# Latent attention: normalisation of the probabilities on GpSimd instead of ScalarE, in a pipeline one step deeper

**Profiler page.** One profiled execution on the slowest core, in us unless ns is written; L12 is line 12 of the kernel. 1 busy time (PEld: TensorE's weight loads), 2 busy tenths in 40 slices (PEclk: granted clock), 3 DMA queues, 4 the chain that ended last, 5 costly groups with the idle time before them and its releaser, 6 DMA issues. The chain is left out here.

```text
span 707.7 us, 13181 instructions
## 1 busy us (share of the span) xinstructions
PE 593.9 (84%) x3766; PEld 526.4 (74%) x3766; DVE 494.3 (70%) x1549; ACT 446.5 (63%) x1240; POOL 361.4 (51%) x309
## 2 busy tenths in 40 slices
PE   3766799999999987689899879798858988899896
PEld 3655698888888886478788757686746878788886
DVE  5665987877777775495565556938665743899996
ACT  3625688888888886676556445404244951799995
POOL 0315245455664650065668665514356875676753
PEclk9668999999999999699999998989989999899999
DMA  8133234224222121444767841100109990023000
GB/s 294 63 137 119 68 94 132 87 90 130 89 83 87 31 99 60 141 128 145 265 202 244 271 128 43 38 16 23 31 1 275 119 156 2 1 46 61 17 16 17
DMA packets 45878, 71.56 MB, mean 101 GB/s; under 512 B 4336, under 2 KB 34928, under 8 KB 45296
## 3 DMA queue, kind: packets, MB, share of 16 engines
q1 hardware_dynamic: 44272, 66.53, 33.1%
q0 software_dynamic: 1536, 4.20, 1.8%
HBM read 51.04 MB, written 15.47 MB: 94 GB/s over the span
## 5 line engine op out<-in xcount | busy, mean ns | idle before, releaser
L1293 POOL TENSOR_TENSOR rw2l<-raw,rw2h 128x1024 fp32r<-128x1024 f32 x23 | 57.9, 2519 | 77.9 <-ACT rw2h L1212 77.8
L1835 POOL TENSOR_TENSOR pn<-ex,rs 128x384 f32<-128x384 f32 x64 | 53.0, 829 | 39.7 <-DVE rs L1770 39.6
L871 POOL TENSOR_TENSOR qt<-qt,bt 64x512 f32<-64x512 f32 x32 | 41.2, 1287 | 53.1 <-DMA bt<-st 51.8
L874 POOL TENSOR_TENSOR ql<-qt,qh 128x512 fp32r<-128x512 f32 x32 | 41.2, 1287 | 48.5 <-ACT qh L821 48.5
L182 PE MATMUL o_ps<-wvh,cxh 128*128 128x256 f32 x128 | 40.9, 319 | 22.0 <-DVE cxl L705 21.7
L182 PEld LDWEIGHTS o_ps<-wvh,cxh 128*128 128x128 f32 x128 | 24.3, 190 | 30.7 <-DVE cxl L705 30.7
L1212 ACT CAST rw2h<-raw 128x1024 fp32r<-128x1024 f32 x23 | 24.1, 1049 | 33.9 <-PE rd_ps L184 25.5
L1720 ACT ACTIVATE ex<-sm,nm 128x256 f32<-128x256 f32 x64 | 33.0, 516 | 16.5 <-DVE nm L1765 16.2
L710 DVE TENSOR_TENSOR ptl<-t_ps,pth 128x384 fp32r<-128x384 f32 x64 | 35.6, 557 | 11.1 <-ACT pth L786 9.3
L1658 PE MATMUL t_ps<-ident,pn 128*128 128x128 f32 x192 | 32.8, 280 | 8.4 <-DVE ptl L1775 7.8
L770 ACT ACTIVATE sm<-sm,least 128x128 f32<-128x128 f32 x64 | 25.7, 402 | 20.8 <-DVE least L686 20.4
(11 more groups left out here) (327 smaller groups left out, 2525.5 us busy)
## 6 DMA issues: line engine op xcount, KB each, us to landing
raw<-in_w SPq DMA_DIRECT2D x23, 512.0 KB, 3.9
raw<-in_w SPq DMA_DIRECT2D x8, 1024.0 KB, 5.3
pk<-in_pairs SPq DMA_DIRECT2D x8, 832.0 KB, 4.6
bt<-st SPq DMA_DIRECT2D x64, 64.0 KB, 2.0
qs<-heads SPq DMA_DIRECT2D x6, 512.0 KB, 17.6
kz<-heads SPq DMA_DIRECT2D x24, 128.0 KB, 11.4
expert_rows<-zero SPq DMA_DIRECT2D x1, 2944.0 KB, 16.9
xg<-expert_rows SPq DMA_DIRECT2D x23, 128.0 KB, 2.9
```

Source lines behind the costliest of these rows:

```text
L871: nc.gpsimd.tensor_add(qt[a % 2][rows, :], qt[a % 2][rows, :], bt[b % 2][rows, :]).then_inc(q_added, 1)
L874: nc.gpsimd.tensor_sub(ql[p % 2][:, j, c * CH:(c + 1) * CH], qt[a % 2][:], qh[p % 2][:, j, c * CH:(c + 1) * CH]).then_inc(q_lo, 1)
L1293: nc.gpsimd.tensor_sub(w2l[i % 3][:], raw2[i % 3][:], w2h[i % 2][:]).then_inc(w2_lo, 1)
L1835: nc.gpsimd.tensor_mul(pn[u % 3][:].rearrange("p (i c) -> p i c", c=P), ex[u % 4][:, 0:LIVE].rearrange("p (i c) -> p i c", c=P), rs[u % 4] ...
```

**Old kernel.**

| what | value |
|---|---|
| median of 3 runs | 712.27 us (710.33 to 715.72) |
| the profiled execution's own time | 709.54 us |
| its span in the trace | 707.7 us |
| busy over the span: PE, PEld, DVE, ACT, POOL | 84%, 74%, 70%, 63%, 51% |
| granted TensorE clock, mean | 0.936 (1.00 in each stretch from 100 to 260 us) |
| normalising writes on ScalarE (L779, L780), starts of the second | 62.4 to 277.4 us, so 215.0 / 63 = 3.41 us a step |
| one normalisation on ScalarE, start of L779 to end of L780 | 202.87 to 203.68 us |
| busy in 180 to 220 us (40 us): PE, DVE, ACT, POOL | 37.57, 31.71, 33.61, 23.33 us |
| foldings on TensorE: start to the next product's start | 201.72 to 202.62 us, 205.16 to 205.93 us |
| rotary part on GpSimd (L855), early half expert (L882), scatter (L889) | 0.75, 2.39, 0.99 us each |

**Reference program.**

```python
q = rmsnorm(hidden_states @ q_a_w.T, q_a_ln_w) @ q_b_w.T
q_nope, q_pe = (q[..., :NOPE], q[..., NOPE:])
kv = rmsnorm(ckv, kv_a_ln_w) @ kv_b_w.T
k_nope, v = (kv[..., :NOPE], kv[..., NOPE:])
q_pe = q_pe * cos + rotate_half(q_pe) * sin
k_pe = k_pe * cos + rotate_half(k_pe) * sin
scores = jnp.einsum('bhqd,bhkd->bhqk', query, key_s) * SCALE
scores = jnp.where(causal[None, None], scores, -jnp.inf)
probs = jax.nn.softmax(scores.astype(jnp.float32), axis=-1).astype(query.dtype)
attn = jnp.einsum('bhqk,bhkd->bhqd', probs, v)
return attn.transpose(0, 2, 1, 3).reshape(B, S, H * VD) @ o_w.T
```

**Change tried.**

`norm` leaves ScalarE and becomes one GpSimd instruction over 128x384 with the reciprocals broadcast from a three-column `rs`; a second small reciprocal fills the third column. `turn`, `context` and `output` come one step later for a unit, and `STEPS` is one longer. On VectorE the reciprocals move behind `probs_lo` and `context_lo`; on ScalarE `exp` moves to the front of a step. GpSimd's program is written by steps, with `norm` first. `qt` has four buffers instead of two and `wvh`, `wvl` two instead of three; the folding of value and output weights moves from auxiliary slot 1 to slot 4.

```diff
@@ -495,11 +495,11 @@
         spare = (E - SPARE) * KD * 2 * INTER
         wqh = [L.within(f"wqh{i}", [P, 2, 2 * P], F32R, spare + 4 * P * i) for i in range(2)]
         wql = [L.within(f"wql{i}", [P, 2, 2 * P], F32R, spare + 4 * P * (2 + i)) for i in range(2)]
-        qt = [L.within(f"qt{i}", [P, CH], F32, spare + 16 * P + CH * i) for i in range(2)]
-
-        st = [L.within(f"st{i}", [P, CH], F32, spare + 16 * P + CH * (2 + i)) for i in range(2)]
-        wvh = [L.sb(f"wvh{i}", [P, 2, D], F32R, ctx=ctx) for i in range(3)]
-        wvl = [L.sb(f"wvl{i}", [P, 2, D], F32R, ctx=ctx) for i in range(3)]
+        qt = [L.within(f"qt{i}", [P, CH], F32, spare + 16 * P + CH * i) for i in range(4)]
+
+        st = [L.sb(f"st{i}", [P, CH], ctx=ctx) for i in range(2)]
+        wvh = [L.sb(f"wvh{i}", [P, 2, D], F32R, ctx=ctx) for i in range(2)]
+        wvl = [L.sb(f"wvl{i}", [P, 2, D], F32R, ctx=ctx) for i in range(2)]
         qh = [L.sb(f"qh{i}", [P, 2, T], F32R, ctx=ctx) for i in range(2)]
...
         sums = [L.sb(f"sums{i}", [P, 2], ctx=ctx) for i in range(2)]
-        rs = [L.sb(f"rs{i}", [P, 2], ctx=ctx) for i in range(2)]
+        rs = [L.sb(f"rs{i}", [P, 3], ctx=ctx) for i in range(2)]
...
         PIECE = {2: (0, 0), 3: (0, 1), 5: (1, 0), 6: (1, 1)}
+        TURN = {0: 0, 2: 1, 3: 2, 4: 3, 5: 4, 6: 5}
         swapped = [sem("swapped0"), sem("swapped1")]
-        STEPS = range(-LEAD, U + 5)
+        STEPS = range(-LEAD, U + 6)
...
                         sp.wait_ge(scaled, a + 1)
-                        wait(sp, q_added, a - 3)
...
                     p, i = n // AUX, n % AUX
-                    if i > 1 and i not in PIECE:
+                    if i not in TURN:
                         return
-                    out = x_ps[n % 2]
-                    if i in (2, 3):
-                        pe.wait_ge(w_lo, 2 * p + i - 1)
+                    out = x_ps[TURN[i] % 2]
+
+                    if i in (3, 6):
+                        pe.wait_ge(w_lo, 2 * p + i // 3)
                     else:
-
-                        wait(pe, scaled, 4 * p + {0: 0, 1: -1, 5: 2, 6: 1}[i])
+                        wait(pe, scaled, 4 * p + {0: -1, 2: 0, 4: 1, 5: 2}[i])
...
-                    elif i == 1:
+                    elif i == 4:
...
                 for step in STEPS:
                     if 0 <= step < U:
                         scores(step)
+                    if 0 <= step - 5 < U:
+                        output(step - 5)
+                    if 0 <= step - 3 < U:
+                        turn(step - 3)
                     if 0 <= step - 4 < U:
-                        output(step - 4)
-                    if 0 <= step - 2 < U:
-                        turn(step - 2)
-                    if 0 <= step - 3 < U:
-                        context(step - 3)
+                        context(step - 4)
                     if 0 <= step + LEAD < NAUX:
                         aux(step + LEAD)
...
                     wait(dve, normed, u - 1)
-                    nc.vector.reciprocal(rs[u % 2][:], sums[u % 2][:]).then_inc(inverted, 1)
+                    nc.vector.reciprocal(rs[u % 2][:, 0:2], sums[u % 2][:])
+                    nc.vector.reciprocal(rs[u % 2][:, 2:3], sums[u % 2][:, 1:2]).then_inc(inverted, 1)
...
                     nc.vector.tensor_mul(st[b % 2][rows, :].rearrange("p (b s) -> p b s", b=2), src[rows], sin[rows])
-                    wait(dve, q_lo, a - 1)
-                    nc.vector.tensor_mul(qt[a % 2][:].rearrange("p (b s) -> p b s", b=2), src, tab).then_inc(scaled, 1)
...
                 for step in STEPS:
@@ -747,14 +749,14 @@
                     if 0 <= step + LEAD - 1 < NAUX:
                         aux_fold_lo(step + LEAD - 1)
                         aux_scale(step + LEAD - 1)
-                    if 0 <= step - 4 < U and step % 2:
-                        add_out((step - 4) // 2)
+                    if 0 <= step - 5 < U and step % 2 == 0:
+                        add_out((step - 5) // 2)
+                    if 0 <= step - 3 < U:
+                        probs_lo(step - 3)
+                    if 0 <= step - 4 < U:
+                        context_lo(step - 4)
                     if 0 <= step - 1 < U:
                         invert(step - 1)
-                    if 0 <= step - 2 < U:
-                        probs_lo(step - 2)
-                    if 0 <= step - 3 < U:
-                        context_lo(step - 3)
...
-                def norm(u):
-                    act.wait_ge(inverted, u + 1)
-                    wait(act, turned, u - 1)
-                    i = u % 2
-                    nc.scalar.activation(pn[i][:, 0:P], ex[i][:, 0:P], ACT.Copy, scale=rs[i][:, 0:1])
-                    nc.scalar.activation(pn[i][:, P:3 * P], ex[i][:, P:3 * P], ACT.Copy,
-                                         scale=rs[i][:, 1:2]).then_inc(normed, 1)
...
                         hi = wqh[p % 2][:, :, 0:4 * CKV].rearrange("p k (j c) -> p k j c", c=CKV)[:, :, 0:4:3, :]
                         nc.scalar.copy(hi, src).then_inc(w_hi, 1)
-                    elif i == 1:
-                        act.wait_ge(aux_done, 6 * p + 2)
-                        wait(act, out_done, 8 * (p - 2))
-                        src = x_ps[n % 2][:].rearrange("p (h d) -> p h d", h=2)
-                        nc.scalar.copy(wvh[p % 3][:], src).then_inc(w_hi, 1)
...
                 rotary_hi(0)
                 for step in STEPS:
-                    if step % 8 == 1 and 3 <= step // 8 < 3 + 2 * EARLY:
+                    if step % 8 == 3 and 3 <= step // 8 < 3 + 2 * EARLY:
                         expert_hi((step // 8 - 3) // 2, (step // 8 - 3) % 2)
-                    if 0 <= step - 2 < U:
-                        norm(step - 2)
-                    if (step + LEAD) % AUX == 6 and (step + LEAD) // AUX + 1 < PAIRS:
+                    if 0 <= step - 1 < U:
+                        exp(step - 1)
+                    if (step + LEAD) % AUX == 7 and (step + LEAD) // AUX + 1 < PAIRS:
                         rotary_hi((step + LEAD) // AUX + 1)
                     if 0 <= step + LEAD - 1 < NAUX:
                         fold_hi(step + LEAD - 1)
-                    if 0 <= step + LEAD - 3 < NAUX:
-                        queries_hi(step + LEAD - 3)
-                    if 0 <= step - 1 < U:
-                        exp(step - 1)
-                    if 0 <= step - 2 < U:
-                        probs_hi(step - 2)
+                    if 0 <= step + LEAD - 4 < NAUX:
+                        queries_hi(step + LEAD - 4)
                     if 0 <= step - 3 < U:
-                        context_hi(step - 3)
+                        probs_hi(step - 3)
+                    if 0 <= step - 4 < U:
+                        context_hi(step - 4)
...
+                def norm(u):
+                    pool.wait_ge(inverted, u + 1)
+                    wait(pool, turned, u - 1)
+                    nc.gpsimd.tensor_mul(pn[u % 2][:].rearrange("p (i c) -> p i c", c=P),
+                                         ex[u % 2][:].rearrange("p (i c) -> p i c", c=P),
+                                         rs[u % 2][:].unsqueeze(2).broadcast_to([P, 3, P])).then_inc(normed, 1)
+
+                def rotate(n):
+
+                    p, i = n // AUX, n % AUX
+                    c, j = PIECE[i]
+                    a, b, rows = 4 * p + 2 * c + j, 2 * p + c, rope_rows(j)
+                    wait(pool, L.scattered, 16 * issued)
+                    pool.wait_ge(swapped[j], 16 * 2 * (b + 1))
+                    nc.gpsimd.tensor_add(qt[a % 4][rows, :], qt[a % 4][rows, :], bt[b % 2][rows, :]).then_inc(q_added, 1)
+                    pool.wait_ge(q_added, a + 1)
+
+                def queries_lo(n):
+                    p, i = n // AUX, n % AUX
+                    c, j = PIECE[i]
+                    a = 4 * p + 2 * c + j
+                    pool.wait_ge(q_hi, a + 1)
+                    wait(pool, scored, 8 * (p - 1))
+                    nc.gpsimd.tensor_sub(ql[p % 2][:, j, c * CH:(c + 1) * CH], qt[a % 4][:],
+                                         qh[p % 2][:, j, c * CH:(c + 1) * CH]).then_inc(q_lo, 1)
+                    pool.wait_ge(q_lo, a + 1)
+
+                def early(e, h):
+                    m = slice(h * INTER, (h + 1) * INTER)
+                    pool.wait_ge(early_hi, 2 * e + h + 1)
+                    nc.gpsimd.tensor_sub(L.w1l[:, e, :, m], L.raw1[:, e, :, m],
+                                         L.w1h[:, e, :, m]).then_inc(early_lo, 1)
+                    pool.wait_ge(early_lo, 2 * e + h + 1)
+
+                issued = 0
                 rotary_lo(0)
-                for p in range(PAIRS):
-                    for a in range(4 * p, 4 * p + 4):
-                        c, j = a % 4 // 2, a % 2
-                        b, rows = 2 * p + c, rope_rows(j)
-                        if a % 4 == 3 and p + 1 < PAIRS:
-                            rotary_lo(p + 1)
-
-                        wait(pool, q_lo, a)
```

(84 more changed lines are left out.)

**Outcome.** Slower: a run takes 2.3% more time than it did.

The changed kernel takes 723.73 us (median of 4 runs, 722.85 to 727.40) against 711.3 us: a ratio of 1.0228, 95% interval 1.017 to 1.0286. It is slower, by 2.3% or about 16 us. From 100 to 260 us the granted clock is 1.00 in every trace of this document.

A forecast was written before the change was run, and what follows sets the result against it. TensorE was taken to bound latent attention: 0.27 us less in each of 64 steps saves 17 us, less about 3 for the deeper pipeline and perhaps 2 for tight orders: 712 - 12 = 700 us, 8 in 10 between 692 and 713.

The forecast's parts named there:

- The step that failed: Latent attention: 0.75 us of normalising off ScalarE and a whole step between exp and its use bring 3.41 to 3.14 us.
- TensorE's full queue takes 24.1 us in eight steps: Latent attention: score products, query pieces and folds fill TensorE for 24.1 us; uncovered cxl waits add 1.0: 3.14 us a step.
- The removal of 0.75 us from ScalarE shortens the step: Latent attention: normalising leaves ScalarE, some 0.75 us per step, to cut lateness of cxl; the step falls by 0.27 us.
- GpSimd stays under TensorE: Latent attention: GpSimd with normalising added needs 22.1 us in eight steps, under TensorE's 24.1 us.
- The way to a slower end that the prediction named: GpSimd, working in order, sets latent attention's pace at 3.6 us a step: 727 us; slower by over 1% had chance 0.10.
- VectorE stays below TensorE: Latent attention: the reciprocal's second instruction adds 0.16 us to VectorE, which still stays below TensorE.
- The deeper pipeline costs 3 us at the end: End of latent attention: the deeper pipeline gives back one step, about 3 us.
- The layers behind simply shift: Layers after latent attention: untouched by the change, they should start earlier; no separate size given.

**Why the prediction was wrong.**

The prediction was 700 us: the 64 steps of latent attention were to fall from 3.41 to 3.14 us each. They rose to 3.70 us, and the kernel from 711.3 to 723.73 us (ratio 1.0228).

**The main cause.** The change moves exp to the front of ScalarE's step, ahead of the casts of the folded weights (`wqh`, `wvh`) and of the queries (`qh`). Exp needs VectorE's mask of the same step; the casts need nothing of it. Behind exp they come 0.89 us and a wait later. VectorE, which works in order, needs the folds' casts right after its mask and stood idle for them 11.9 + 10.7 = 22.6 us in 15 steps (4.3 us in 2 steps before), and TensorE's weight loads waited 23.3 us (5.4 before) for `ql`, which hangs on the query casts. With only exp put back behind the casts the kernel took 708.09 us (ratio 0.9944) and 3.36 us a step: it gives back the whole loss. Of the 2.9 us that this edit saves per pair of heads (eight steps, 29.0 to 26.1 us), 3.80 - 2.98 and 4.28 - 3.08, together 2.0 us, lie in the two steps with a fold's cast, the first of which holds a query cast too; 3.50 - 3.02 = 0.5 us in a step with a query cast alone; and 0.4 us net in the two steps where a pair starts and TensorE waits for `ql` (3.59 to 2.98 us, and 3.83 to 4.05 us). The converse holds too, in a smaller size: the kernel before with exp alone moved early took 716.68 us (ratio 1.0108), and its waits for the folds' casts rose from 4.3 to 24.3 us.

**The step that failed** is the one that took the 0.75 us off ScalarE and the whole step between exp and its use to be enough to let TensorE set the pace. It looked at who uses exp, the reciprocals, and not at what stands behind exp on ScalarE. The waits ahead of the reciprocals did go (33.5 us before, 1.1 us after), but VectorE now waited 22.6 instead of 4.3 us at the folds' casts and 41.4 instead of 9.3 us at the probabilities' cast (`pth`). ScalarE's busy time from 100 to 260 us fell from 133.04 to 93.97 us while the stage grew longer: the order on it, not its load, set the pace.

The Trainium skill says on the page "PSUM — Partial Sum Buffer", section "Engine vs sequencer instructions", that the queues of ScalarE, VectorE and GpSimd are strict first in, first out. The trace agrees: a cast whose product TensorE had issued by 195.82 us started at 198.07 us, behind 1.36 us of idling for a mask that it didn't need and behind exp.

**Point by point.**

- *TensorE's full queue takes 24.1 us in eight steps, about 25.1 with the two steps that have nothing to cover `cxl`.* In the middle of the stage no run went below it: with exp put back behind the casts, and GpSimd's addition and difference cut to half their columns from the third pair on, eight steps in the middle of the stage took 25.4 us. The changed kernel took 29.0.
- *The removal of 0.75 us from ScalarE shortens the step.* Right in direction once the order is mended: with exp back behind the casts, normalising on GpSimd gave 3.36 us a step and on ScalarE 3.59 us (ratio 1.0101). The size is not clean, since in the latter run ScalarE also waited 50.3 us for the reciprocals, which stayed VectorE's last work of a step.
- *GpSimd stays under TensorE (22.1 against 24.1 us in eight steps).* Right as far as the pace goes: with its addition and difference over half their columns from the third pair on, which took GpSimd's busy time from 117.35 to 96.72 us in 160 us, the changed kernel stayed at 724.67 us. The way to a slower end that the prediction named, GpSimd as the pace with 727 us, met the time almost by accident; its mechanism was not there. GpSimd's lateness does cost something, as late `ql` at the start of a pair: with exp back, the lighter GpSimd takes the step there from 4.05 to 3.38 us, and the mean from 3.36 to 3.29, some 4.5 us in all; in the changed kernel it takes a step there from 3.59 to 3.09 us.
- *VectorE stays below TensorE.* Its busy time did (116.14 against 141.63 us from 100 to 260 us), but not busy time and waits together: it stood between two waits for ScalarE in one step.
- *The deeper pipeline costs 3 us at the end.* The last addition of the stage, `XR`, starts 300.3 - 288.4 = 11.9 us after the last mask, against 284.7 - 274.9 = 9.8 us before: 2.1 us more. The stage began 3.8 us earlier, which was not foreseen.
- *The layers behind simply shift.* They did: the last reciprocal of the stage is 14.6 us later and the end 14.9 us.

**What fell of the first explanation.** It held that exp also hurts by standing between the mask and the probabilities' cast. With exp at the very end of ScalarE's step the kernel took 706.77 us (ratio 0.9947) and 3.37 us a step, the same as with exp just behind the query casts (0.9944 and 3.36 us). VectorE's wait for the probabilities' cast fell from 33.6 to 15.1 us, and 19.7 us of waiting for exp ahead of the reciprocals took its place. So only the place of exp against the casts of folds and queries counts.

**What stays open.** With exp back the step is 3.36 us, not 3.14. GpSimd explains 0.07 of that. The start of the stage is another part: the first 15 steps run at 3.70 us against 3.26 in steps 16 to 55 of that run, and in the kernel before at 3.64 against 3.41. The prediction took its step from the middle of the stage, where 3.17 us was reached with exp back and GpSimd lightened, and counted it 64 times. What holds up the first steps was not tried. Nor was it tried to move only the folds' casts or only the query casts ahead of exp, so their shares of the 2.9 us saved per pair are only read from the traces. The other parts of the change, the reciprocals' new place, the deeper pipeline and the new slot of the value fold, were not tried alone.

**What to carry to other kernels.**

When work is taken off an engine and the rest is put in a new order, follow each remaining instruction and ask what now stands ahead of it: an instruction that must wait (exp for a mask of the same step) belongs behind those that need not (casts of data that were made a step ago). In a pipeline by steps on engines that work in order, a fallen busy share says little; look for pairs of engines that wait for each other within one step, and add up the chain through both. A rival whose time comes near the measured one is not thereby the cause: taking 18% off GpSimd's busy time left the kernel at 724.67 us, and moving one ScalarE call took it from 723.73 to 708.09 us.

**What the runs showed of the hardware.**

Normalising 128x384 with a broadcast multiplier on GpSimd took 827 ns, on ScalarE in two instructions 0.81 us from the start of the first to the end of the second. VectorE's difference `ptl`, which reads PSUM and SBUF, took 555 ns in the changed kernel and 557 ns in the one before, with GpSimd busy 117.35 and 85.65 us from 100 to 260 us. The Trainium skill, "GPSIMD Engine Reference", section "1. Specifications", says that GpSimd's ways to SBUF are shared with VectorE, with contention for VectorE's instructions in a 2-port mode or with two SBUF inputs; no such contention shows in these rows, and `ptl` has only one SBUF input.
